# One layer of local and latent attention with a ternary feed-forward: six score banks, latent probabilities normalised per token, a weight copy issued later, a branch placed earlier

## What was changed

- Stage one's local tiles use six banks instead of four (banks 4 and 5 join), and eight slots of row maxima instead of four. The scratch banks of sequences 0 and 1 move accordingly.
- Latent probabilities are summed per token on DVE (`sum_latents`, `latent_rec`), multiplied by the reciprocals on POOL (`scale_latents`) and only then transposed; the ones matmuls, `onesr` and DVE's `remote_norm` go. ACT copies the mixed latents out (`move_remote`).
- The masked spread of the queries (`spread_queries`) stays on DVE for sequence 0 and goes to POOL for sequences 1 to 3.
- ACT's queue issues three loads (two of weights, the constants); POOL issues the copy of the feed-forward weights after waiting for the masks.
- ACT's five sums over the weights move from stage one to behind its last exp; the high half of the transposed x1 is copied by ACT (`high_x1`) instead of DVE.
- PE's branch stands behind `values(2)`, and the output projection of sequence 1, the transposes of x1 and the latent scores of sequence 2 are inside it. DVE computes the flag later, and the order of its mix changes.

```diff
-RT_AT = NT + 2
+RT_AT = NT + 4
...
+WIDE_RING = (3, 0, 1, 2, 4, 5)
+BANK = [WIDE_RING[(t - 2 * NT) % 6] if 2 * NT <= t < 2 * NSC else RING[t % 4] for t in range(len(ORDER))]
...
-        misc = [(bank[6], bank[7]), (bank[4], bank[5]), (bank[6], bank[7]), (bank[6], bank[7])]
-        rem_bank = [bank[0], bank[3], bank[0], bank[0]]
+        misc = [(bank[4], bank[5]), (bank[6], bank[7]), (bank[6], bank[7]), (bank[6], bank[7])]
+        lat = [(bank[6], bank[7]), (bank[7], bank[6]), (bank[6], bank[7]), (bank[6], bank[7])]
+        rem_bank = [bank[6], bank[7], bank[0], bank[0]]
+        lat_values = [bank[6], bank[7], bank[6], bank[6]]
...
+        def held_by(t):
+
+            return max(s for s in range(t) if BANK[s] == BANK[t])
...
-            a, e = WEIGHT["gates"]
-            sp.dma_start(ws[:, WEIGHT["k"][0]:a], wall[:, WEIGHT["k"][0]:a]).then_inc(w_in, 16)
-            sp.dma_start(ws[:, e:NWEIGHT], wall[:, e:NWEIGHT]).then_inc(w_in, 16)
-            sp.dma_start(cst[:, :], const[:, 0:NHELD]).then_inc(c_in, 16)
-            for i in range(2):
-                sp.dma_start(att[i]["gqa"][LD:P, :], const[LD:P, CONST["chunk"][0]:CONST["chunk"][1]]).then_inc(lane_in, 16)
-                sp.dma_start(att[i]["gka"][LD:P, :, :], const[LD:P, CONST["cmask"][0]:CONST["cmask"][1]].rearrange("p (h n) -> p h n", h=LH)).then_inc(lane_in, 16)
-                if i == 0:
-                    sp.dma_start(of(1, "xTs")[:, :], xT[P:2 * P, :]).then_inc(xT_in[1], 16)
-                    sp.dma_start(of(0, "pT")[0:W, 0, :], mask).then_inc(m_in, 16)
+            load_masks(sp, 0)
+            sp.dma_start(of(1, "xTs")[:, :], xT[P:2 * P, :]).then_inc(xT_in[1], 16)
+            sp.dma_start(of(0, "pT")[0:W, 0, :], mask).then_inc(m_in, 16)
+            load_masks(sp, 1)
...
-            pool.dma_start(wstage, wff).then_inc(stage_in, 16)
...
+            pool.wait_ge(lane_in, 64)
             pool.wait_ge(m_in, 16)
+            pool.dma_start(wstage, wff).then_inc(stage_in, 16)
...
-            for i in range(2):
-                nc.gpsimd.memset(att[i]["vbd"][:, :, :, :], 0.0).then_inc(vbd_zero, 1)
+            nc.gpsimd.memset(att[0]["vbd"][:, :, :, :], 0.0).then_inc(vbd_zero, 1)
+
+            def spread_queries(b):
+
+                pool.wait_ge(q_ready, b + 1)
+                for h in range(HG):
+                    nc.gpsimd.tensor_scalar(of(b, "qx")[:, h, :], of(b, "q32")[:, :], c("hmask")[:, h:h + 1], None, ALU.mult).then_inc(q_spread[b], 1)
+
+            def scale_latents(b):
+
+                pool.wait_ge(lat_rec, b + 1)
+                for k in range(NT):
+                    n = lats(k)
+                    part = of(b, "plat")[:, k, :, 0:n]
+                    nc.gpsimd.tensor_tensor(part, part, lrec[:, b, k, :].unsqueeze(2).to_broadcast([P, LH, n]), ALU.mult).then_inc(lat_scaled, 1)
 
...
             def scores_phase(b, f):
+                scale_latents(b)
...
+                if b == 2:
+                    spread_queries(3)
                 inv_std(b, 0)
...
+            spread_queries(1)
+            scale_latents(0)
+            nc.gpsimd.memset(att[1]["vbd"][:, :, :, :], 0.0).then_inc(vbd_zero, 1)
+            scale_latents(1)
             for t in range(4 * NG):
                 add_halves(t)
+            spread_queries(2)
...
+            def move_remote(b):
+                act.wait_ge(full["rnum"], b + 1)
+                act.wait_ge(v_ready, 16 * b + 16)
+                nc.scalar.activation(of(b, "remn")[:, :], lat_values[b][:, :], ACT.Copy).then_inc(rem_ready, 1)
...
+            def high_x1(b):
+
+                act.wait_ge(full["xt"], b + 1)
+                nc.scalar.activation(xh[b % 2][:, :], misc[b][1][:, :], ACT.Copy).then_inc(xh_ready, 1)
...
+            act.dma_start(ws[:, WEIGHT["k"][0]:a], wall[:, WEIGHT["k"][0]:a]).then_inc(w_in, 16)
+            act.dma_start(cst[:, :], const[:, 0:NHELD]).then_inc(c_in, 16)
+            act.dma_start(ws[:, e:NWEIGHT], wall[:, e:NWEIGHT]).then_inc(w_in, 16)
...
             for t in BOTH:
                 exp(t - 2)
                 i = t - BOTH[0]
+                if i == 3:
+                    spread_values(0, [0, 1])
+                if 4 <= i < 8:
+                    turned(0, i - 4)
                 if i == 5:
-                    act.wait_ge(ff_in, 16)
-                if i % 2 == 1 and 5 <= i < 15:
-                    sum_low_halves((i - 5) // 2)
-                if 3 <= i < 7:
-                    turned(0, i - 3)
+                    spread_values(0, [2])
+                if i == 7:
+                    spread_values(0, [3])
+                if i == 8:
+                    move_remote(0)
                 if 9 <= i < 13:
                     turned(1, i - 9)
-                if 0 <= i < 4:
-                    spread_values(0, [i])
-                if 12 <= i < 16:
-                    spread_values(1, [i - 12])
+                if i in (9, 11, 12, 13):
+                    spread_values(1, [(9, 11, 12, 13).index(i)])
+                if i == 15:
+                    move_remote(1)
             exp(BOTH[-1] - 1)
             exp(BOTH[-1])
-
+            act.wait_ge(ff_in, 16)
             move_q(2)
+            sum_low_halves(0)
+            sum_low_halves(1)
             move_k(2)
+            sum_low_halves(2)
+            sum_low_halves(3)
+            sum_low_halves(4)
             move_gq(2)
             move_v(2)
             spread_values(2, range(P // W))
+            high_x1(0)
             exp(at(2, 0))
             exp(at(2, 1))
+            high_x1(1)
...
-            def remote_norm(b):
-                dve.wait_ge(full["rden"], b + 1)
-                nc.vector.reciprocal(of(b, "rrec")[:, :], misc[b][1][:, :]).then_inc(rem_rec, 1)
-                dve.wait_ge(rem_rec, b + 1)
-                dve.wait_ge(full["rnum"], b + 1)
-                nc.vector.tensor_tensor(of(b, "remn")[:, :], misc[b][0][:, :], of(b, "rrec")[:, :], ALU.mult).then_inc(rem_norm, 1)
+            def sum_latents(b, k):
+
+                dve.wait_ge(p_ready, at(b, k) + 1)
+                nc.vector.tensor_reduce(lsum[:, b, k, :], of(b, "plat")[:, k, :, 0:lats(k)], AX.X, ALU.add).then_inc(lat_summed, 1)
+
+            def latent_rec(b):
+                dve.wait_ge(lat_summed, NT * b + NT)
+                nc.vector.reciprocal(lrec[:, b, :, :], lsum[:, b, :, :]).then_inc(lat_rec, 1)
 
...
+            def local_rec(b):
+                dve.wait_ge(full["den"], b + 1)
+                nc.vector.reciprocal(of(b, "rrec")[:, :], misc[b][1][:, :]).then_inc(den_rec, 1)
+
...
+                dve.wait_ge(xh_ready, b + 1)
+                nc.vector.tensor_tensor(xl[b % 2][:, :], misc[b][1][:, :], xh[b % 2][:, :].bitcast(F32), ALU.subtract).then_inc(xhl, 2)
...
+                    if k == NT + 1:
+                        for i in range(NT):
+                            sum_latents(b, i)
+                        latent_rec(b)
...
-                remote_norm(b)
...
-            for t in range(NT, 2 * NT):
-                row_max(t)
-            spread_queries(1)
+            sum_latents(0, 0)
+            sum_latents(0, 1)
+            row_max(4)
+            sum_latents(0, 2)
+            row_max(5)
+            sum_latents(0, 3)
+            latent_rec(0)
+            row_max(6)
+            row_max(7)
             for t in BOTH:
                 row_max(t)
-                if t >= BOTH[3]:
+                if t == BOTH[1]:
+                    for k in range(NT):
+                        sum_latents(1, k)
+                    latent_rec(1)
+                if t % 2 == 1 and t > BOTH[1]:
                     transpose(t - 3)
-                if t == BOTH[-3]:
-                    remote_norm(0)
-            for t in BOTH[-3:]:
-                transpose(t)
-            largest_of_partitions()
+                    transpose(t - 2)
             gate_remote(0)
-            set_flag()
-            remote_norm(1)
-            combine(0)
+            transpose(BOTH[-2])
+            transpose(BOTH[-1])
             pool_tokens(2)
             gate_remote(1)
+            local_rec(0)
+            combine(0)
+            local_rec(1)
             residual(0)
             combine(1)
             normalise(0, 0, x1_ready)
+            largest_of_partitions()
             spread_latents(2)
+            set_flag()
             residual(1)
             split_x1(0)
-            spread_queries(2)
-            normalise(1, 0, x1_ready)
-            split_x1(1)
             prepare_feed_forward()
             for k in range(NT):
                 row_max(at(2, k))
+            normalise(1, 0, x1_ready)
+            row_max(at(2, NT))
+            split_x1(1)
 
...
-                    last = nc.tensor.matmul(misc[b][1][W * p:W * p + W, :], c("onesr"), plT[:, p, :], start=True, stop=True)
-                last.then_inc(full["rden"], 1)
-                for p in range(NG):
```

(120 more changed lines are left out.)

39 lines of the change are left out of this document (16 added, 23 removed).

## The computation

```python
Q, K, V = x @ wq, x @ wk, x @ wv                       # 16 heads of 8
sc = einsum('bhnid,bhnjd->bhnij', Qb, Kw) / sqrt(8)    # blocks of 32 queries, 64 keys
p = softmax(where(mask, sc, -inf)); local = p @ Vw
GQ = x @ wgq                                           # 8 latent heads of 8
GK, GV = mean over chunks of 8 tokens of (x @ wgk), (x @ wgv)   # 64 latents
lp = softmax(where(lmask, GQ @ GK.T / sqrt(8), -inf))
rem = (lp @ GV) @ r_out_w
gl, gr = sigmoid(Q * gate_local_w), sigmoid(Q * gate_remote_w)  # summed per head
x = layernorm(x + (gl * local + gr * rem) @ w_out)
h = silu(x @ w1 * s1) * (x @ w2 * s2)                  # 128 -> 512
h = gelu(h @ h1 * t1); h = gelu(h @ h2 * t2)
x = layernorm(x + h @ w3 * s3)
```

## The kernel as it stood

| what | before |
|---|---|
| median of three runs | 296.77 us (295.54 to 297.8) |
| profiled execution | 299.77 us, span 297.9 us |
| PE busy | 228.5 us (77%) |
| DVE busy | 162.1 us (54%) |
| ACT busy | 125.3 us (42%) |
| POOL busy | 82.2 us (28%) |
| granted TensorE clock, mean | 0.873 of full speed |
| chain that ended last | PE 58%, DVE 19%, ACT 9%, issue 8%, DMA 4% |

### One profiled run, no edit

How to read it: one execution, slowest core, us unless ns; L and a number is a source line. 1 busy time by engine, 2 the same in 40 slices (tenths; PEclk the granted TensorE clock), 3 DMA queues, 4 the chain that set the end, 5 groups by cost and what they waited for, 6 DMA issues and landing times.

```text
span 297.9 us, 7762 instructions
## 1 busy us (share of the span) xinstructions
PE 228.5 (77%) x3419; PEld 157.2 (53%) x3419; DVE 162.1 (54%) x300; ACT 125.3 (42%) x243; POOL 82.2 (28%) x101
## 2 busy tenths in 40 slices
PE   2069789886796443559989978988888979899980
PEld 0025465364244341236645766765456768688880
DVE  0035643367678668403788861457875965821044
ACT  1024647368600620103654583336644442694300
POOL 4093002122300101001245250062573424060023
PEclk9999977598779757555899997989999999999997
DMA  8899610000100300000000000012000000100002
GB/s 281 253 184 357 192 30 4 2 7 6 34 2 4 87 27 0 2 4 2 5 3 0 3 0 2 0 48 73 2 2 2 1 2 0 35 0 2 0 0 70
DMA packets 8275, 12.91 MB, mean 43 GB/s; under 512 B 688, under 2 KB 5504, under 8 KB 8176
## 3 DMA queue, kind: packets, MB, share of 16 engines
q1 hardware_dynamic: 7360, 6.81, 8.9%
q0 software_dynamic: 880, 5.58, 5.2%
HBM read 11.07 MB, written 3.93 MB: 50 GB/s over the span
## 4 chain that ended last, share of the span: by engine, by line
PE 58%; DVE 19%; ACT 9%; issue 8%; DMA 4%; SPq 1%; POOL 0%; POOLq 0%; DVEq 0%; ACTq 0%
PE bank L845 17%; PE bank L822 9%; PE bank L906 5%; DMA cst<-const 4%; PE bank L831 4%; PE bank L815 4%; DVE rrec L614 3%; ACT vbd L418 3%; PE bank L804 3%; PE bank L921 3%; DVE rrec L628 2%; DVE pT L587 2%; PE bank L896 2%; PE bank L977 2%; DVE x L609 2%
## 5 line engine op out<-in xcount | busy, mean ns | idle before, releaser
L845 PE MATMUL bank<-hh_f,w 128*128 128x512 f32 x112 | 46.6, 416 | 6.7 <-POOL hl_f L339 3.4
L580 DVE TENSOR_REDUCE nmax<-bank 128x8 fp32r<-128x512 f32 (+3 forms) x48 | 29.3, 617 | 40.4 <-PE bank L822 31.4
L845 PE MATMUL bank<-hl_f,w 128*128 128x512 f32 x112 | 44.6, 399 | 0.0
L319 POOL TENSOR_TENSOR hs<-pT 128x256 f32<-128x256 f32 x32 | 23.0, 733 | 46.1 <-DVE pT L587 46.1
L386 ACT ACTIVATE ploc<-bank 128x512 f32<-128x512 f32 x32 | 19.1, 599 | 27.6 <-PE bank L831 26.1
L822 PEld LDWEIGHTS bank<-k,qx 32*32 32x32 f32 x2048 | 23.7, 114 | 12.0 <-issue 12.0
L339 POOL TENSOR_TENSOR hl_f<-h32a_f,hh_f 128x512 fp32r<-128x512 f32 x12 | 15.2, 1279 | 52.1 <-ACT hh_f L440 52.1
L822 PE MATMUL bank<-k,qx 32*32 32x64 f32 x2048 | 27.4, 247 | 2.8 <-issue 2.6
L845 PEld LDWEIGHTS bank<-hh_f,w 128*128 128x128 f32 x112 | 21.5, 192 | 13.8 <-issue 4.5
L831 PE MATMUL bank<-nmax,identr 128*128 128x512 f32 (+3 forms) x48 | 24.9, 550 | 2.1 <-DVE nmax L580 2.1
L845 PEld LDWEIGHTS bank<-hl_f,w 128*128 128x128 f32 x112 | 21.5, 192 | 4.8 <-issue 0.5
(11 more groups left out here) (120 smaller groups left out, 422.8 us busy)
## 6 DMA issues: line engine op xcount, KB each, us to landing
wstage<-wff POOLq DMA_DIRECT2D x1, 2560.0 KB, 11.4
w<-wstage POOLq DMA_DIRECT2D x1, 2560.0 KB, 10.3
xTs<-xT SPq DMA_DIRECT2D x4, 256.0 KB, 3.7
x<-x SPq DMA_DIRECT2D x4, 256.0 KB, 5.2
tl<-gstage SPq DMA_DIRECT2D x4, 256.0 KB, 3.4
tr<-gstage SPq DMA_DIRECT2D x4, 256.0 KB, 3.9
out<-x SPq DMA_DIRECT2D x4, 256.0 KB, 2.3
ws<-wall SPq DMA_DIRECT2D x2, 128.0 KB, 7.2
```

The source lines that it names most:

```text
L319: nc.gpsimd.tensor_tensor(of(b, "hs")[:, g, S // 2 * half:S // 2 * half + S // 2].rearrange("p (n w) -> p n w", w=W), keys[:, 0, :, :], ke ...
L580: nc.vector.tensor_reduce(nmax[:, t % 4, :], sbank(t)[:, 0:UB * n].rearrange("p (u n) -> p u n", n=n), AX.X, ALU.max, negate=True).then_in ...
L845: last = nc.tensor.matmul(ps[:, :], wm, xm, start=(m == 0), stop=(m == len(terms) - 1))
```

## Expected

The prediction took the kernel to be bound by different things in turn; opening -7, stage one -7, mix -12 and sequences 2 and 3 -6 sum to -32 us, giving 265 us, 253 to 282 in eight cases of ten.

## On the chip

Run time went down by 9.8%.

The changed kernel takes 267.75 us at the median of four runs (266.84 to 270.29), the kernel before 297.28 us beside it (295.54 to 299.55). The ratio is 0.9016, 95% interval 0.8928 to 0.9105: 29.5 us less. The profiled execution took 270.29 us, with a span of 268.5 us; it is the slowest of the four.

What follows compares the result with a forecast made beforehand.

Steps and rivals of the forecast that it cites:

- The opening: Wait of 12.4 us for the constants: with the feed-forward weight copy issued behind them they come some 7 us earlier, -7 us.
- strongest way to the other side: POOL's spreads and scalings, behind its wait for the weight copy, hold up PE in stage one and later: about 303 us.
- Stage one: Local scores of stage one: six banks let a third pair start, taking most of PE's 8 us idle, -7 us.
- The mix: Mix of sequences 0 and 1: reciprocal, multiply, query spread and two copies leave DVE, the longest engine, -12 us.
- partly exposed: PE's branch in the mix, 3.56 us of issue: moves but stays partly exposed, as DVE needs the projection behind it.
- Sequences 2 and 3: Scoring phases' ends: reciprocals and multiplies that PE waits out go, 8 us; sums and scaling give 2 back, -6 us.

## Looking back

### Why the prediction was right in sum, and where it was wrong

The main cause: in the mix of sequences 0 and 1 DVE is the chain, and work left it or moved behind it. The mix, from the end of stage one (the scoring of these two sequences) to the first scores of sequence 2, was 46.8 us before and is 30.6 us after, 16.2 of the 29.5 us gained. DVE's busy time in it fell by 9.0 us and its idle time by 7.2. What shows that DVE's work sets its length: with a reciprocal and a multiply of the old size put back on DVE there, feeding nothing, 4.0 us of work, the mix took 33.8 instead of 30.6 us. (The whole kernel's runs scatter too widely to show it: 267.00 and 269.20 us, and two of 272.01 and 273.31, against 266.84 to 270.29.) With the old order of the mix (the residual of sequence 0 ahead of the second reciprocal) the mix took 32.3 us. With the branch put back the kernel took 268.33 us, no measurable difference; but the mix and sequence 2 together took 97.7 us instead of 93.9, at a clock of 0.79 instead of 0.89 in sequence 2, so whether the branch's place has a share stays open. The rest is read from the traces and no run isolates it. DVE's wait of 2.15 us for the product of the mixed latents is gone. PE reaches the projection of sequence 0 earlier: DVE waited 3.75 us for it before and 1.85 even in the old order. And between the normalisation of sequence 0 and the first scores of sequence 2 (21.4 us before, 15.7 after) the query spread and two copies left DVE, and the normalisation of sequence 1 moved behind the row maxima.

Point by point, the forecast of 265 us against 267.75:

- The opening (up to the first local scores), -7 for constants that come earlier, was right in kind. The chain waited 12.39 us for constants and now waits 4.11 us for weights; the first local scores start 9.6 us earlier. But it is not worth that much: with the opening alone put back the kernel took 271.40 us, 3.65 us more. Stage one was then 37.3 us long: POOL has the query spread ready in time, where after the change PE waits 2.52 us for it, and the clock was 0.82 instead of 0.72. So the forecast's strongest way to the other side, POOL held up by its wait for the weight copy, did happen: POOL stood 9.54 us for the copy, and PE 2.52 us for POOL. That is far from the 38 us between the two forecast times, 265 and 303.
- Stage one, -7 for most of PE's idle time: the two profiles show 2.5 us, 45.1 and 42.6. The six banks do carry a gain: with four banks and all else kept the kernel took 273.60 us, 5.85 us more, and stage one 50.3 us. So the rest of the change costs some 5 us there by these profiles. The 2.52 us for POOL's spread are in it, and so is the clock, 0.72 against 0.77 before; no run parts them. The 2.5 us is also a low reading: four kernels with the same code in stage one took 38.4 to 41.5 us there.
- The mix, -12 for work that leaves DVE: mis-sized, 16.2. That removed DVE work counts nearly in full was right (a reciprocal and a multiply put back, 4.0 us, made the mix 3.2 us longer); what was left out, as the traces show it, is the work moved behind the row maxima and the earlier projection. The branch, "partly exposed", is exposed in full: DVE waits 6.91 us for the projection behind it, 4.79 of them issue.
- Sequences 2 and 3, -6: this step failed. The forecast said that each scoring phase ends on a reciprocal and a multiply "which PE waits out". The chain did pass through them, but PE ran two hidden-layer products meanwhile and waited only 0.42 and 1.29 us. And the change moved the latent transposes two tiles later, so that PE now waits 2.54 us in each phase for the last of them. Both stretches together went from 169.4 to 168.3 us, and with the old normalisation put back for these two sequences the kernel took 264.29 us, where by the forecast it would have been 6 us slower than 267.75: the normalisation per token gains nothing there. Whether it costs the 3.5 us of the medians isn't shown, as sequence 2 alone moved by 3.8 us between profiles of the same code.

So the sum came out near by luck: by these two profiles the mix and the opening gave 7 us more than forecast, and stage one and the later sequences about 9 us less, and the errors cancelled. The single terms are no firmer than the profiles: the one after the change is the slowest of its four runs, and stage one and sequence 2 came out up to 4.2 and 3.8 us shorter in other profiles of the same code.

### What to carry to other kernels

A reciprocal on the chain of waits is not a price: look at how long the engine that needs it stood idle ahead of it, since the chain names a link even where its slack is 0.4 us. Work moved off a chain onto a slower engine can come back as a wait where that engine has its own queue (here 2.52 us of PE's time); ask when the first consumer needs it. Where the clock moves, judge a stage by several profiles, or by the stage's clock beside its length.

### What the runs showed of the hardware

Sequence 2 ran the same code in the changed kernel and in the four with the opening, the mix's order, the reciprocal or the banks altered, and took 63.3 us at a granted clock of 0.89, 60.7 at 0.94, 60.7 at 0.94, 61.6 at 0.92 and 59.5 at 0.97. One such fall of the clock in the changed kernel, at the wait for the transposed probabilities (window, length, PE, PEld, DVE, ACT, POOL, clock, DMA share, GB/s):

```profile
124.00:126.00 2.00, 0.14 (x4) 0.15 (x8) 1.87 (x4) 1.15 (x3) 1.85 (x2) 1.00 0.00 0
126.00:129.00 3.00, 3.00 (x13) 1.60 (x8) 0.57 (x2) 1.12 (x3) 2.84 (x5) 0.60 0.00 0
129.00:131.00 2.00, 2.00 (x7) 1.45 (x6) 0.77 (x2) 1.46 (x2) 0.73 (x1) 0.74 0.01 4
131.00:163.00 32.00, 28.50 (x269) 21.31 (x268) 13.32 (x27) 18.03 (x37) 12.42 (x10) 1.00 0.00 1
```

PE was busy 0.14 of 2.00 us, and then ran at 0.60 and 0.74 before 1.00 returned. By an estimate from the second and third rows, 3 us at 0.60 and 2 at 0.74, the fall behind the wait of 2.54 us cost some 1.7 us more. In stage one of the changed kernel the clock stood at its lower level, 0.50 (1.2 GHz), from 31 to 52 us, though PE's rows show it busy without a break from 35.5 us on.

A query spread of 128x512 takes POOL 1565 ns and DVE 478 ns, 3.3 times. The Trainium skill, page "GPSIMD Engine Reference", section "Engine selection", puts two-input elementwise work on GpSimd at about twice VectorE's time and one-input work at roughly line rate; for this one-input multiply the measurement says otherwise, and decides.

With the spread back on DVE one of its four instructions in stage one took 3002 ns, against a median of 480, while POOL multiplied and cleared tiles without a break from 24.24 to 28.84 us. The Trainium skill, page "SBUF — State Buffer", section "Who interferes with whom", says that a `tensor_scalar` may use a port that VectorE shares with GpSimd, and that the one who comes second is blocked for the whole instruction. The 3002 ns agree with the blocking, but the spread lasted longer than any one instruction of POOL there (at most 1.80 us): it began at 26.11 us during a multiply of POOL, and ended at 29.11, behind a memset that POOL began at 27.04. No run tried the same spread with POOL idle at that place.
